# A perceiver kernel: another order of the passes in two cross attentions, and other engines for three PSUM copies

## The chip, the cores and the metric

The kernel runs on one core of a Trainium2 chip. The metric is the device time of one launch in microseconds (us), the median of three runs.

## The reference

Twelve sublayers add to a residual `x` of 16 batches x 64 tokens x 256. The change touches the code that computes the fourth and the tenth, cross attentions of 16 heads of width 16 over a context of 1601 rows of 128 for each batch. The fourth is shown; the tenth is the same without the biases.

```python
qh = (q @ Wq + bq).reshape(B, LQ, HEADS, D_K).transpose(0, 2, 1, 3)   # q = layernorm(x)
kh = (k @ Wk + bk).reshape(B, LKV, HEADS, D_K).transpose(0, 2, 1, 3)  # k = v = ctx_512
vh = (v @ Wv + bv).reshape(B, LKV, HEADS, D_K).transpose(0, 2, 1, 3)
scores = jnp.einsum('bhqd,bhkd->bhqk', qh, kh) / np.sqrt(D_K)
attn = jax.nn.softmax(scores, axis=-1)
out = jnp.einsum('bhqk,bhkd->bhqd', attn, vh)
return out.transpose(0, 2, 1, 3).reshape(B, LQ, D_MODEL) @ Wo + bo
```

## The kernel before

Both attentions call `head_attention` (L2037 to L2440), the fourth sublayer with `first` set. It is one block in which every engine runs its own list of instructions, with semaphores between them. The 1601 keys of a batch are 13 tiles of up to 128 keys (the last has 65), taken two at a time: `turns` is 7 units for a batch, `total` is 112 units for 16 batches. The units are pipelined by hand. In cycle `t` TensorE computes, in this order (L2291 to L2310):

- `scores_turned(t)` (L2237): the shifted scores of unit t with the keys on the partitions. Four matmuls put minus the row maximum into four PSUM banks (L2243), 32 small ones add keys x queries (L2252). ScalarE then takes the exponentials, `exps` (L2321).
- `values(t + 10)` (L2210, matmuls L2216): the value projection of a later unit, into the one "side" bank. VectorE copies it out, `values_out` (L2397, with a bias L2400).
- `weighted(t - 1, 0)` (L2257, matmuls L2272): the first key tile of the unit before, exponentials x values, into bank 7.
- `scores(t + 8)` (L2220, matmuls L2231): the scores of a later unit with the queries on the partitions, into four banks. VectorE reduces each of the four to its maxima, `block_max` (L2372).
- `keys(t + 12)` (L2199, matmuls L2206): key projection, into the side bank. ScalarE copies it out, `keys_out` (L2330).
- `weighted(t - 1, 1)`: the second key tile.

Some passes come once a batch. `max_turned` (L2282) transposes the row maxima into the side bank in cycle 7b - 1, at its end, and VectorE makes the shift out of it (`shift_rows`, L2385), which `scores_turned` of the next cycle needs. `sums_spread` (L2288) spreads the softmax sums into the side bank in cycle 7b + 12; ScalarE copies them (`sums_out`, L2341), VectorE inverts them (L2405) and multiplies (L2407). With `first` set, `context(n)` (L2196) also transposes the context, in four of the seven cycles of a batch, at the end of the cycle, and ScalarE copies it out (`context_out`, L2349). The second call reads the turned context from memory instead.

Two things set who waits for whom. Banks 0 to 5 are a ring: `scores_turned` and `scores` each take the next four banks, and ahead of its first matmul each waits until all four have been read by their last reader (`wait_fill`). Since the two passes share six banks, `scores_turned(t + 1)` needs the last two banks that `scores_turned(t)` filled and the first two that the `scores` pass of cycle t filled. The side bank is single: `wait_side` waits until the fill before it, in the order of the list `due`, has been taken. VectorE's list in a cycle is `values_out`, `block_max`, `row_max` (L2379, once a batch), `shift_rows`, `normal_out`.

In cycles -13 to -1 only the passes of later units exist (the lead-in); from cycle 100 on keys, values and scores end one after another.

Of the kernel before, what the change touches and what calls it, by code (L numbers as in the profile page):

```python
# [34 lines left out]
BATCH, SEQ, DIM = 16, 64, 256  # L35
# [2001 lines left out]
def head_attention(core, room, Q, made, wv, biased, wo, wo_rows, oT, scale):  # L2037
# [31 lines left out]
    filled, cleared, inverted = core.semaphore("constants_ready"), core.semaphore("wo_cleared"), core.semaphore("row_scale_ready")  # L2069
    landed, stored = core.semaphore("weights_landed"), core.semaphores("context_stored", 2)  # L2070
    cycles = range(-c_lead, total + 6)
# [25 lines left out]
    turn_at, out_at, spread_at = -1, 7, 12  # L2097
    fill_no, act_no, dve_no, taken_by = {}, {}, {}, []
    for t in cycles:
# [3 lines left out]
        if unit(t + k_lead) is not None:  # L2103
            due.append(("keys", t + k_lead))
        if (b := at_batch(t, turn_at)) is not None:
            due.append(("turn", b))
        if (b := at_batch(t, spread_at)) is not None:
            due.append(("spread", b))
        if (n := context_part(t)) is not None:
            due.append(("context", n))  # L2110
        for fill in due:
            fill_no[fill] = len(taken_by)
            count, by = (dve_no, side_dve) if fill[0] in ("values", "turn") else (act_no, side_act)
            count[fill] = len(count)
            taken_by.append((by, count[fill]))
# [19 lines left out]
    with ExitStack() as own:  # L2135
# [11 lines left out]
        with nc.Block() as block:  # L2147
            @block.sync
            def _(sp):
# [5 lines left out]
                for b in range(BATCH):  # L2155
                    if first:
                        sp.wait_ge(side_act.sem, side_act.at(act_no["context", b * turns + context_fills - 1] + 1))
# [19 lines left out]
            def _(pe):  # L2177
# [6 lines left out]
                def wait_context(b, to):  # L2184
                    if first:
                        pe.wait_ge(side_act.sem, side_act.at(act_no["context", b * turns + to // 512] + 1))
                    else:
                        pe.wait_ge(room.landed[b % 2].sem, room.landed[b % 2].at(room.per_batch * (b // 2 + 1)))
# [68 lines left out]
                def weighted(t, n):  # L2257
                    b, j = divmod(t, turns)
                    if n == len(tiles_of(j)):
                        return  # L2260
                    if n == 0:
                        if j == 0 and b >= 1:
                            pe.wait_ge(o_taken.sem, o_taken.at(b))
                        pe.wait_ge(side_dve.sem, side_dve.at(dve_no["values", t] + 1))
                        pe.wait_ge(exp_done.sem, exp_done.at(4 * t + 4))
                    kt = 2 * j + n
                    kk = keys_of[kt]
                    for c in range(DC):
                        for a in range(2):
                            g = 2 * c + a  # L2270
                            for i in range(groups):
                                last = nc.tensor.matmul(PS[32 * i:32 * i + wide, out_bank, g * SEQ:(g + 1) * SEQ],  # L2272
                                                        V[0:kk, b % 2, kt, 8 * a + 4 * c + i, :],
                                                        probs[0:kk, t % ring, i, n, c, a * SEQ:(a + 1) * SEQ],
                                                        start=(kt == 0 and g == 0), stop=(kt == KT - 1), skip_group_check=True)
                    if n == len(tiles_of(j)) - 1:
                        last.then_inc(av_done.sem, 1)
# [35 lines left out]
            def _(act):  # L2313
# [25 lines left out]
                def sums_out(b):  # L2339
                    act.wait_ge(side_ready.sem, side_ready.at(fill_no["spread", b] + 1))  # L2340
                    nc.scalar.copy(inverse[:, b % 2, :], PS[:, side, 0:4 * SEQ]).then_inc(side_act.sem, 1)  # L2341

                def context_out(n):
                    b, j = divmod(n, turns)
                    cols = min(512, KEYS - 512 * j)
                    if j == 0 and b >= 2:
                        act.wait_ge(stored[b % 2].sem, stored[b % 2].at(16 * (b // 2)))
                    act.wait_ge(side_ready.sem, side_ready.at(fill_no["context", n] + 1))
                    nc.scalar.copy(room.y[b % 2][:, 512 * j:512 * j + cols], PS[:, side, 0:cols]).then_inc(side_act.sem, 1)  # L2349

                nc.scalar.activation(warm[:], core.ident[0:1, 0:1], ACT.Exp)
                for t in cycles:
                    if unit(t) is not None:
                        exps(t)
                    if unit(t + k_lead) is not None:
                        keys_out(t + k_lead)
                    if (b := at_batch(t, spread_at)) is not None:
                        sums_out(b)
                    if (n := context_part(t)) is not None:
                        context_out(n)  # L2360
                    if (b := at_batch(t, out_at)) is not None:
                        weighted_out(b)
# [771 lines left out]
```

## Time and profile before

| | |
|---|---|
| median of three runs | 5930.26 us (5925.66 to 5937.99) |
| the profiled execution: its own time, its span | 5930.26 us, 5928.5 us |
| TensorE, VectorE, ScalarE, GpSimd busy, share of the span | 85%, 55%, 36%, 16% |
| mean granted TensorE clock | 0.893 |
| first call, 2055 to 2790 us: TensorE, VectorE, ScalarE busy | 665.2, 379.6, 320.4 of 735 us |
| second call, 4765 to 5460 us: the same | 631.1, 373.6, 293.5 of 695 us |
| the middle of the first call, 2105 to 2700 us: TensorE busy, granted clock | 557.6 of 595 us, 1.00 |

A granted clock of 1.00 is 2.4 GHz and one of 0.50 is 1.2 GHz. PE is TensorE, DVE is VectorE, ACT is ScalarE. The time outside the two calls belongs to the other ten sublayers.

### The profile page before, as it was taken

What the parts mean: (1) busy time and instruction counts of PE and PEld (TensorE: products, weight loads), DVE (VectorE), ACT (ScalarE), POOL (GpSimd) and SP (SyncE); (2) the same over time, 40 slices, a digit from 0 to 9 for tenths busy, and PEclk for the clock granted to TensorE, in tenths of its full rate; (3) what the DMA queues carried; (4) which work ended last, traced back from release to release, by engine and by line L of the source; (5) the groups of instructions that cost most, each with busy time, mean ns of one, the idle gap of its engine ahead of it and who ended that gap; (6) DMA issues with size and microseconds to landing.
All of it is one profiled execution on the core that took longest, in us unless ns stands there. A gap on an engine that the chain in (4) does not pass through costs nothing. (4 is left out here: it accounts for less than half of the span.)

```text
span 5928.5 us, 114734 instructions
## 1 busy us (share of the span) xinstructions
PE 5020.8 (85%) x45710; PEld 3724.4 (63%) x45710; DVE 3277.9 (55%) x5626; ACT 2125.8 (36%) x3979; POOL 954.6 (16%) x423
## 2 busy tenths in 40 slices
PE   6879999987599899997756899986579989997877
PEld 4658888874489655555212788875159945555465
DVE  5367777762644455554699433354943355554453
ACT  1245555541155344443221333242024434443121
POOL 0022222100012000000365122142512200000200
PEclk8889999998599899999766899998779989999885
DMA  1010000001111111110010111033311010000020
GB/s 56 27 34 21 14 21 14 14 18 32 38 50 50 29 46 36 45 32 26 36 45 33 65 42 42 21 83 68 92 43 43 28 35 19 25 25 31 29 66 29
DMA packets 193278, 222.86 MB, mean 38 GB/s; under 512 B 44787, under 2 KB 166468, under 8 KB 184676
## 3 DMA queue, kind: packets, MB, share of 16 engines
q1 hardware_dynamic: 188772, 208.54, 11.3%
q10 hardware_dynamic: 4096, 8.40, 0.6%
q8 instruction: 313, 5.13, 0.4%
q14 instruction: 97, 0.79, 0.0%
HBM read 170.09 MB, written 15.34 MB: 31 GB/s over the span
## 5 line engine op out<-in xcount | busy, mean ns | idle before, releaser
L2372 DVE TENSOR_REDUCE block_max<-PS 128x1 f32<-128x512 f32 (+1 forms) x896 | 505.7, 628 | 203.6 <-PE PS L2231 203.6
L1632 PE MATMUL PS<-input_part,part_up 128*128 128x512 f32 x2304 | 552.1, 392 | 18.4 <-DVEq L1713 8.6
L1645 PEld LDWEIGHTS PS<-part_down,hidden_part 128*128 128x128 f32 x4608 | 548.6, 188 | 2.1
L1645 PE MATMUL PS<-part_down,hidden_part 128*128 128x256 f32 x4608 | 549.1, 281 | 0.0
L2321 ACT ACTIVATE probs_turned<-PS 128x512 f32<-128x512 f32 (+1 forms) x896 | 435.0, 571 | 314.6 <-PE PS L2252 314.6
L1632 PEld LDWEIGHTS PS<-input_part,part_up 128*128 128x128 f32 x2304 | 434.3, 189 | 110.3 <-DVEq L1713 9.3
L1685 ACT ACTIVATE hidden<-PS,b 128x512 f32<-128x512 f32 x384 | 265.0, 690 | 650.6 <-PE PS L1632 636.1
L844 PE MATMUL PS<-context_turned,queries 128*128 128x512 f32 x1728 | 411.9, 382 | 25.2 <-issue 18.5
L876 PE MATMUL PS<-probs_turned,context_part 128*128 128x256 f32 (+2 forms) x3120 | 409.2, 286 | 3.7 <-DVE weighted L953 3.7
L1721 DVE TENSOR_TENSOR hidden_part<-hidden,hidden_part 128x512 fp32r<-128x512 f32 x384 | 293.8, 774 | 182.9 <-ACT hidden_part L1675 182.1
L905 ACT CAST probs_turned<-PS 128x512 fp32r<-128x512 f32 x576 | 261.9, 511 | 358.6 <-PE PS L856 358.6
L876 PEld LDWEIGHTS PS<-probs_turned,context_part 128*128 128x128 f32 (+1 forms) x3120 | 382.7, 191 | 4.4 <-DVE probs_turned L919 4.3
L2630 POOL TENSOR_TENSOR fresh<-zT,b_all 128x1024 f32<-128x1024 f32 x64 | 214.4, 3350 | 988.7 <-DMA c_all<-bc_turned 850.7
L919 DVE TENSOR_TENSOR probs_turned<-PS,probs_turned 128x512 fp32r<-128x512 f32 x576 | 311.0, 582 | 97.4 <-ACT probs_turned L905 95.5
L844 PEld LDWEIGHTS PS<-context_turned,queries 128*128 128x128 f32 x1728 | 311.0, 196 | 85.7 <-issue 21.9
L2663 PE MATMUL PS<-prod,ident 128*128 128x512 f32 x256 | 208.4, 961 | 150.4 <-DVE prod L2649 150.4
L2272 PEld LDWEIGHTS PS<-probs_turned,values 128*17 128x17 f32 x13312 | 194.8, 97 | 189.6 <-issue 185.5
L911 ACT ACTIVATE probs<-PS,minus_max 128x1024 f32<-128x1024 f32 (+1 forms) x288 | 268.7, 935 | 87.6 <-DVE minus_max L964 86.7
L1552 POOL TENSOR_TENSOR part_up<-raw_up,part_up 128x2048 fp32r<-128x2048 f32 x24 | 110.4, 4600 | 1176.2 <-ACT part_up L1669 646.2
L1745 DVE SCALAR_TENSOR_TENSOR acc<-PS,gates,acc 128x256 f32<-128x256 f32 x192 | 92.2, 484 | 368.5 <-PE PS L1645 368.5
L959 DVE TENSOR_REDUCE row_max<-PS 128x1 f32<-128x1024 f32 (+1 forms) x288 | 272.7, 982 | 41.8 <-PE PS L844 41.3
L2644 DVE TENSOR_TENSOR_SCAN state<-decay,fresh 128x1024 f32<-128x1024 f32 x64 | 281.4, 4396 | 8.8 <-POOL fresh L2630 8.8
(427 smaller groups left out, 8391.6 us busy)
## 6 DMA issues: line engine op xcount, KB each, us to landing
context_rows<-in_ctx SPq DMA_DIRECT2D x40, 768.0 KB
raw_up<-in_L_ffn_W SPq DMA_DIRECT2D x16, 1024.0 KB, 4.8
raw_down<-in_L_ffn_W SPq DMA_DIRECT2D x16, 1024.0 KB, 4.8
ctx_turned<-context_turned SPq DMA_DIRECT2D x16, 800.5 KB, 4.8
context_turned<-ctx_turned SPq DMA_DIRECT2D x16, 800.5 KB
b_all<-bc_turned SPq DMA_DIRECT2D x16, 512.0 KB, 3.6
c_all<-bc_turned SPq DMA_DIRECT2D x16, 512.0 KB, 4.7
raw_up<-in_L_ffn_wg_w SPq DMA_DIRECT2D x8, 1024.0 KB, 4.8
```

What stands on the lines that cost most here:

```text
L844: last = nc.tensor.matmul(S[:, 512 * j:512 * j + cols], qs[a][:, v, p * P:(p + 1) * P], yT[b][:, v, 512 * j:512 * j + cols], start=(m == 0 ...
L876: last = nc.tensor.matmul(O_ps, yp[a][0:kk, u, k, :], probsT[b][0:kk, par, k, :], start=(k == 0 and m == 0), stop=(k == KT - 1 and m == 2))
L911: nc.scalar.activation(probs[:, local % 2, cols], S[:, cols], ACT.Exp, bias=bias[:, local % 2:local % 2 + 1], scale=scale, accum_out=total ...
L919: nc.vector.tensor_tensor(rest, bank, lead, ALU.subtract).then_inc(t_dve.sem, 1)
L959: nc.vector.tensor_reduce(top[:, q, half:half + 1], S[:, cols], AX_X, ALU.max).then_inc(step.sem, 1)
L1632: last = nc.tensor.matmul(PS[:, k % ring + 2 * x, :], bank.parts[name][a][:, c, f * P:(f + 1) * P], h[b][:, c, half * 512:(half + 1) * 512 ...
L1645: last = nc.tensor.matmul(PS[:, 4 + t % outs, 0:DIM], aT[a][:, f, t * P:(t + 1) * P], bank.parts["down"][b][:, f, :], start=(f == 0 and m ...
L1685: nc.scalar.activation(a32[:, k % depth, :], PS[:, k % ring, :], func, bias=b1s[:, bass.ds(e, 1), k % FC:k % FC + 1].squeeze(1)).then_inc( ...
L1721: nc.vector.tensor_tensor(hidden_part(1, k), a32[:, k % depth, :], hidden_part(0, k), ALU.subtract).then_inc(a_split.sem, 1)
L2321: nc.scalar.activation(probs[0:kk, t % ring, i, 0:many].rearrange("p k c s -> p (k c s)"), PS[0:kk, (st_fill(t) + i) % banks, 0:many * 2 * ...
L2372: nc.vector.tensor_reduce(part[:, b % 2, chunks[0]:chunks[-1] + 1, i, u // 2], bank, AX_X, ALU.max).then_inc(max_done.sem, 1)
L2644: nc.vector.tensor_tensor_scan(state[:, c % 2, :], decay[:, c % 2, :], fresh[:, c % 2, :], 0.0, ALU.mult, ALU.add).then_inc(h_ready.sem, 1)
```

## The change

The side bank is now used in the order values, turn (row maxima), spread (sums), keys, context. The row maxima are turned right behind `values`; the two halves of `weighted` run together behind that; the sums are spread in cycle 7b + 8 in place of 7b + 12, right behind `weighted`; then `keys`, and `scores` behind `keys`; `context` stays last. VectorE inverts the spread sums out of PSUM itself, where ScalarE copied them first, and it copies the turned context too. Its list in a cycle is `values_out`, `shift_rows`, `normal_out`, `block_max`, `row_max`, `context_out`. ScalarE copies the weighted sum (`weighted_out`) ahead of `keys_out` in place of behind it. The loop has three cycles less at its end. The number of matmuls, their shapes, the banks and the lead of each pass stay.

```diff
-    cycles = range(-c_lead, total + 6)
+    cycles = range(-c_lead, total + 3)
...
-    turn_at, out_at, spread_at = -1, 7, 12
+    turn_at, spread_at = -1, 8
...
             due.append(("values", t + v_lead))
-        if unit(t + k_lead) is not None:
-            due.append(("keys", t + k_lead))
         if (b := at_batch(t, turn_at)) is not None:
             due.append(("turn", b))
         if (b := at_batch(t, spread_at)) is not None:
             due.append(("spread", b))
+        if unit(t + k_lead) is not None:
+            due.append(("keys", t + k_lead))
...
-            count, by = (dve_no, side_dve) if fill[0] in ("values", "turn") else (act_no, side_act)
+            count = act_no if fill[0] == "keys" else dve_no
...
-                def weighted(t, n):
+                def weighted(t):
                     b, j = divmod(t, turns)
+                    if j == 0 and b >= 1:
+                        pe.wait_ge(o_taken.sem, o_taken.at(b))
+                    pe.wait_ge(side_dve.sem, side_dve.at(dve_no["values", t] + 1))
+                    pe.wait_ge(exp_done.sem, exp_done.at(4 * t + 4))
+                    for n, kt in enumerate(tiles_of(j)):
...
                         values(t + v_lead)
+                    if (b := at_batch(t, turn_at)) is not None:
+                        max_turned(b)
                     if unit(t - 1) is not None:
-                        weighted(t - 1, 0)
+                        weighted(t - 1)
+                    if (b := at_batch(t, spread_at)) is not None:
+                        sums_spread(b)
+                    if unit(t + k_lead) is not None:
+                        keys(t + k_lead)
                     if unit(t + s_lead) is not None:
                         scores(t)
-                    if unit(t + k_lead) is not None:
-                        keys(t + k_lead)
-                    if unit(t - 1) is not None:
-                        weighted(t - 1, 1)
-                    if (b := at_batch(t, turn_at)) is not None:
-                        max_turned(b)
-                    if (b := at_batch(t, spread_at)) is not None:
-                        sums_spread(b)
                     if (n := context_part(t)) is not None:
                         context(n)
...
                         exps(t)
+                    if (b := at_batch(t, spread_at - 1)) is not None:
+                        weighted_out(b)
                     if unit(t + k_lead) is not None:
                         keys_out(t + k_lead)
-                    if (b := at_batch(t, spread_at)) is not None:
-                        sums_out(b)
-                    if (n := context_part(t)) is not None:
-                        context_out(n)
-                    if (b := at_batch(t, out_at)) is not None:
-                        weighted_out(b)
...
                 def normal_out(b):
-                    dve.wait_ge(side_act.sem, side_act.at(act_no["spread", b] + 1))
-                    nc.vector.reciprocal(inverse[:, b % 2, :], inverse[:, b % 2, :]).then_inc(inverted.sem, 1)
-                    dve.wait_ge(inverted.sem, inverted.at(b + 1))
+                    dve.wait_ge(side_ready.sem, side_ready.at(fill_no["spread", b] + 1))
+                    nc.vector.reciprocal(inverse[:, b % 2, :], PS[:, side, 0:4 * SEQ]).then_inc(side_dve.sem, 1)
+                    dve.wait_ge(side_dve.sem, side_dve.at(dve_no["spread", b] + 1))
...
+                def context_out(n):
+                    b, j = divmod(n, turns)
+                    cols = min(512, KEYS - 512 * j)
+                    if j == 0 and b >= 2:
+                        dve.wait_ge(stored[b % 2].sem, stored[b % 2].at(16 * (b // 2)))
+                    dve.wait_ge(side_ready.sem, side_ready.at(fill_no["context", n] + 1))
+                    nc.vector.tensor_copy(room.y[b % 2][:, 512 * j:512 * j + cols], PS[:, side, 0:cols]).then_inc(side_dve.sem, 1)
...
                         values_out(t + v_lead)
+                    if (b := at_batch(t, turn_at)) is not None:
+                        shift_rows(b)
+                    if (b := at_batch(t, spread_at)) is not None:
+                        normal_out(b)
                     if unit(t + s_lead) is not None:
                         block_max(t)
                         if (t + s_lead) % turns == turns - 1:
                             row_max((t + s_lead) // turns)
-                    if (b := at_batch(t, turn_at)) is not None:
-                        shift_rows(b)
-                    if (b := at_batch(t, spread_at)) is not None:
-                        normal_out(b)
+                    if (n := context_part(t)) is not None:
+                        context_out(n)
```

## Rows read from the trace of the kernel before

**Rows 1.** Windows view: stretch, length, busy PE, PEld, DVE, ACT, POOL, PEclk, DMA share, GB/s.

```profile
4830.00:5400.00 570.00, 536.44 (x10676) 325.58 (x10678) 322.41 (x559) 254.77 (x534) 0.00 (x0) 1.00 0.07 21
```

**Rows 2.** Timeline of TensorE, one cycle of the second call: start, length, engine, line.

```profile
5129.06 0.51 PE L2243 MATMUL PS<-minus_max,ones_wide 32*128 32x512 f32 x4
...
5130.39 1.13 PE L2216 MATMUL PS<-L_xattn_Wv,context_turned 128*128 128x256 f32 x4
5131.45 0.64 PE L2272 MATMUL PS<-probs_turned,values 128*17 128x64 f32 x32
5132.02 1.14 PE L2231 MATMUL PS<-keys_turned,queries 32*128 32x512 f32 x8
5133.09 1.13 PE L2206 MATMUL PS<-context_turned,wk 128*128 128x512 f32 x2
5134.15 0.64 PE L2272 MATMUL PS<-probs_turned,values 128*17 128x64 f32 x32
```

**Rows 3.** The same timeline, the short and the once-a-batch passes.

```profile
5137.68 0.67 PE L2231 MATMUL PS<-keys_turned,queries 32*128 32x65 f32 x16
...
5140.18 0.67 PE L2288 MATMUL PS<-weighted,sum_spread 128*128 128x256 f32 x2 [0.21 <-ACT keys_turned L2330]
5140.78 0.39 PE L2243 MATMUL PS<-minus_max,ones_wide 32*128 32x256 f32 x4
...
5141.54 1.13 PE L2216 MATMUL PS<-L_xattn_Wv,context_turned 128*128 128x256 f32 x4
...
5146.15 0.30 PE L2282 MATMUL PS<-ident,row_max 128*128 128x128 f32 x1 [0.21 <-ACT keys_turned L2330]
5147.44 0.50 PE L2243 MATMUL PS<-minus_max,ones_wide 32*128 32x512 f32 x4 [0.99 <-DVE minus_max L2385]
...
5188.15 0.50 PE L2243 MATMUL PS<-minus_max,ones_wide 32*128 32x512 f32 x4 [0.99 <-DVE minus_max L2385]
```

**Rows 4.** Timeline of TensorE, one batch of the first call.

```profile
2396.86 0.50 PE L2243 MATMUL PS<-minus_max,ones_wide 32*128 32x512 f32 x4 [0.99 <-DVE minus_max L2385]
...
2414.17 0.63 PE L2196 MATMUL PS<-ident,context_rows 128*128 128x128 f32 x4 [0.21 <-ACT keys_turned L2330]
...
2439.90 0.51 PE L2243 MATMUL PS<-minus_max,ones_wide 32*128 32x512 f32 x4 [0.99 <-DVE minus_max L2385]
```

**Rows 5.** Timeline of the second call near its end, TensorE and VectorE.

```profile
5417.75 0.64 PE L2272 MATMUL PS<-probs_turned,values 128*17 128x64 f32 x32
5417.88 2.48 DVE L2372 TENSOR_REDUCE block_max<-PS 128x1 f32<-128x512 f32 x4 [2.90 <-PE PS L2231]
...
5419.31 0.51 PE L2243 MATMUL PS<-minus_max,ones_wide 32*128 32x512 f32 x4 [0.92 <-DVE block_max L2372]
...
5424.61 1.09 PE L2272 MATMUL PS<-probs_turned,values 128*17 128x64 f32 x64
```

**Rows 6.** Groups by line and form, VectorE, second call: busy, mean ns, idle before.

```profile
L2397 DVE COPY values<-PS 128x512 f32<-128x512 f32 x96 | 66.3, 691 | 150.1 <-PE PS L2216 150.1
L2405 DVE RECIPROCAL row_scale<-row_scale 128x256 f32<-128x256 f32 x16 | 28.1, 1753 | 45.1 <-ACT row_scale L2341 45.1
```

**Rows 7.** Timeline of TensorE and a window, lead-in of the first call.

```profile
2093.99 0.30 PE L2282 MATMUL PS<-ident,row_max 128*128 128x128 f32 x1 [0.78 <-ACT keys_turned L2330]
2095.28 0.60 PE L2243 MATMUL PS<-minus_max,ones_wide 32*128 32x512 f32 x4 [0.99 <-DVE minus_max L2385]
...
2095.00:2100.00 5.00, 4.72 (x48) 3.42 (x48) 0.84 (x2) 2.07 (x4) 0.00 (x0) 0.66 0.00 0
```

**Rows 8.** Timeline of TensorE, lead-in of the second call.

```profile
4791.49 1.40 PE L2206 MATMUL PS<-context_turned,wk 128*128 128x512 f32 x2
...
4821.70 0.50 PE L2243 MATMUL PS<-minus_max,ones_wide 32*128 32x512 f32 x4 [0.99 <-DVE minus_max L2385]
```

**Rows 9.** Waits, second call: us in total, times, longest.

```profile
PEld PS L2272 <- issue: 93.3, 180, 1.5
PEld PS L2206 <- issue: 69.0, 91, 1.0
```

More of the change, by code:

```diff
@@ L2068, in head_attention @@
     norm_done = core.semaphore("out_taken")
[L2069 removed]
+    filled, cleared = core.semaphore("constants_ready"), core.semaphore("wo_cleared")
     landed, stored = core.semaphore("weights_landed"), core.semaphores("context_stored", 2)
[L2071 removed]
+    cycles = range(-c_lead, total + 3)
     def tiles_of(j):
@@ L2112, in head_attention @@
             fill_no[fill] = len(taken_by)
-            count, by = (dve_no, side_dve) if fill[0] in ("values", "turn") else (act_no, side_act)
+            count = act_no if fill[0] == "keys" else dve_no
             count[fill] = len(count)
-            taken_by.append((by, count[fill]))
+            taken_by.append((side_act, count[fill]) if fill[0] == "keys" else (side_dve, count[fill]))
     def st_fill(t):
@@ L2156, in _ @@
                     if first:
-                        sp.wait_ge(side_act.sem, side_act.at(act_no["context", b * turns + context_fills - 1] + 1))
+                        sp.wait_ge(side_dve.sem, side_dve.at(dve_no["context", b * turns + context_fills - 1] + 1))
                         sp.dma_start(core.dram["ctx_turned"][b], room.y[b % 2][:]).then_inc(stored[b % 2].sem, 16)
@@ L2185, in wait_context @@
                     if first:
-                        pe.wait_ge(side_act.sem, side_act.at(act_no["context", b * turns + to // 512] + 1))
+                        pe.wait_ge(side_dve.sem, side_dve.at(dve_no["context", b * turns + to // 512] + 1))
                     else:
@@ L2255, in scores_turned @@
                     last.then_inc(st_ready.sem, 1)
-                def weighted(t, n):
+                def weighted(t):
                     b, j = divmod(t, turns)
[L2259 to L2277, printed above, removed]
@@ new lines, in weighted @@
+                    if j == 0 and b >= 1:
[3 more added lines that the diff above has]
+                    for n, kt in enumerate(tiles_of(j)):
+                        kk = keys_of[kt]
+                        for c in range(DC):
+                            for a in range(2):
+                                g = 2 * c + a
+                                for i in range(groups):
+                                    last = nc.tensor.matmul(PS[32 * i:32 * i + wide, out_bank, g * SEQ:(g + 1) * SEQ],
+                                                            V[0:kk, b % 2, kt, 8 * a + 4 * c + i, :],
+                                                            probs[0:kk, t % ring, i, n, c, a * SEQ:(a + 1) * SEQ],
+                                                            start=(kt == 0 and g == 0), stop=(kt == KT - 1), skip_group_check=True)
@@ L2279, in max_turned @@
+                    last.then_inc(av_done.sem, 1)
                 def max_turned(b):
@@ L2337, in weighted_out @@
                     nc.scalar.copy(O[:, b % 2, :], PS[:, out_bank, 0:4 * SEQ]).then_inc(o_taken.sem, 1)
[L2339 to L2349, printed above, removed]
                 nc.scalar.activation(warm[:], core.ident[0:1, 0:1], ACT.Exp)
@@ L2429, in head_attention @@
     side_dve.passed(len(dve_no))
-    for s in (top_ready, o_taken, norm_done, inverted):
+    for s in (top_ready, o_taken, norm_done):
         s.passed(BATCH)
```

## Prediction

> **What bounds the kernel now.** I read the windows view of the two calls first. In the middle of the second call TensorE is busy 536.4 of 570 us at a granted clock of 1.00, VectorE 322.4, ScalarE 254.8 [rows 1]; the first call is alike (the table above). So both calls are paced by TensorE's list, a microsecond saved on ScalarE is worth nothing, and a wait put into TensorE's list is paid in full. Next comes TensorE's timeline, for the step of each pass: from its start to the start of the next where nothing is waited for (a step is about 0.07 us less than the busy time, since ends overlap). The reader is to see scores_turned 1.33, values 1.06, half of weighted 0.57, scores 1.07, keys 1.06, and again 0.57 [rows 2]: 5.66 us, without a gap. The short forms take 0.60 (scores) and 0.76 (scores_turned), the spread 0.60, the turn 0.30 [rows 3]; for short keys and values I take 0.60 too. Last come the waits between the marks of a batch: 40.71 us in the second call [rows 3], 43.04 us in the first [rows 4]. The second holds 37.9 us of steps (6 full and one short of each pass, 13 halves of weighted), so only 2.8 us of a batch are waits. That is all that better placement can give.
>
> **The ring wait, the largest term.** Scores now comes last, so scores_turned of the next cycle, which needs the first two banks of that scores pass, follows it at once. Before, keys and half of weighted (1.06 + 0.57 = 1.63 us) lay between. How long the banks take is shown where keys is missing, at the end of the call: scores ends its step at 5417.75, block_max starts 0.13 later, and scores_turned starts at 5419.31, released by block_max [rows 5]. That is 1.56 us after the step, so the old cover of 1.63 was just enough and the new one is nothing. I take 1.57. It fits its parts: 0.13, two of four reductions of 0.69 each that start 0.60 apart, 0.14 to release. For the short scores (130 columns in place of 512) I estimate 0.76. A batch has six full waits and one short: 6 x 1.57 + 0.76 = 10.2 us. VectorE is free when scores ends, so the wait isn't longer either.
>
> **The side bank.** Two fills in a row cost the copy between them. A VectorE copy of 128x512 takes 0.69 [rows 6]; with 0.11 to start and 0.14 to release, the next fill can start 0.94 after values. Full weighted covers that; after the last tile of a batch weighted is a single half (0.57) and 0.37 shows, and the turn stands directly behind values, so 0.94 shows once. Turn and weighted then cover shift_rows, and the old 0.99 + 0.21 around the turn [rows 3] is gone; it is in the 2.8. The spread is taken by the reciprocal, 1.75 us [rows 6], and keys now waits for it: 0.67 busy + 1.75 + 0.14 less the step of 0.60 is 1.96 us a batch. Before, ScalarE's copy freed the bank and the reciprocal was nobody's wait. I take the reciprocal out of PSUM as long as out of SBUF. The Trainium skill ("Perfetto Trace Analysis", Optimizing Scalar/DVE Operations) has an access overhead for VectorE of some 125 ns on PSUM against 60 on SBUF; by it the 32 reciprocals would add 2 us in all, and no row here shows the pair.
>
> **Weighted in one piece** gives back: 64 matmuls take 1.09 us [rows 5] where two groups of 32 take 2 x 0.64 less the overlap of 0.07, 1.21. I take 0.12 a unit, 0.72 a batch.
>
> **Sum for a batch of the second call.** Cycles of 7.02, 9.20, 7.10, 6.64, 7.10, 5.82 and 7.78 us, that is 37.9 - 0.7 + 10.2 + 0.37 + 0.94 + 1.96 = 50.7 (rounded steps), against 40.7: +9.95.
>
> **First call.** Each of three full context passes (0.56 us of step [rows 4]) lies inside the ring wait, so it is hidden. But its copy is now on VectorE, queued behind all four reductions: 0.14 + 2.48 [rows 5] + 0.69 + 0.14 = 3.45 us after scores, and values waits for it, where scores_turned ends at 1.57 + 1.32 = 2.89. That is 0.56 three times and about 0.07 for the short one: 1.75. So 50.66 + 1.75 = 52.4 against 43.0: +9.37. From below, with the copy hidden, it is 24 us less over the call.
>
> **Both calls.** Fourteen batches have all passes: 139 and 131 us. The two further units with all passes add 5.0 a call (+1.4 and +3.6). Batch 0 lacks the spread, -1.7; cycles 100 and 101 +0.6; in the last cycles the exponentials pace both orders and the end is about 0.5 us shorter. That makes 143 and 135.
>
> **Lead-in.** Without scores_turned the cycle is shorter and values_out sits behind block_max: 2.62 (all four reductions) + 0.69 + 0.14 + keys 1.06 + scores 1.07 = 5.58 us, where seven cycles and the turn took 30.2 before [rows 8], some 4 each. From the end of scores in cycle -8 to scores_turned(0) I sum 39.1 us with the short passes, against those 30.2: +9. In the first call the context copies stand in the same queue (7.58 us a cycle), before and after are both longer, and I get +10.6 in the same way. Together +19.5. Moved DMAs: the context stores wait for VectorE's copy, at most a few us later, and loads are due eleven cycles later, so nothing. Without clock effects the sum is 143 + 135 + 19 = 297 us.
>
> **The clock.** In this trace it fell once where TensorE had waited 0.78, turned (0.30), and waited 0.99: the granted clock of the next 5 us was 0.66 [rows 7], which is (1 - 0.66) x 5 = 1.7 us lost. In the steady batches, with 0.21, the turn and 0.99 [rows 3, 4], it stayed at 1.00 [rows 1]. The new waits of 1.57 stand alone with 4 us of work around them, and I take them as harmless. The 1.96 at the spread is above what made it fall, with a 1.57 soon behind: 28 places, half of them at 1.6 gives 22 us, bounds 0 and 45. In the lead-ins single waits of 2.4 to 2.9 us stand in each of 7 cycles: 14 x 1.6 = 22, bounds 0 and 30. So +44, and 5928.5 + 297 + 44 = 6270 for the span. The profiled execution's own time is 1.8 us above its span and equals the median, so I forecast 6271 us.
>
> **Rivals.**
> - *The clock stays up.* Every single wait forecast is short, and in rows 3 waits of 1 us leave it alone; against it stands rows 7. Time: 5930 + 297 = 6227. The Trainium skill ("TensorE: Matmul & The Clock Gate", Why this matters for your kernels) warns only of idle gaps longer than any that I forecast; by that rule this rival would hold, and the trace's own fall in rows 7 speaks against it.
> - *The clock falls in ordinary cycles.* If one wait of 1.57 is enough, some 140 more cycles lose 1.6 us: +224, about 6495. For it: 1.57 is near the 1.77 of rows 7. Against it: those came within 2.1 us.
> - *The ring wait is not met,* since reductions free the banks sooner than I read. Then in the second call a batch stays level (40.5) and in the first the context copies still hold values (+5.5 a batch): 77 + 19 + some 5, near 6040. Against it: rows 5 shows the same release without cover.
> - *Faster, by adjacency.* The weight loader waits for issue 93.3 us ahead of weighted and 69.0 ahead of keys in the second call alone [rows 9], 325 us in both. If that were time lost at every change of pass and the new order gave it back, the kernel would reach 5930 + 297 - 325, about 5900. It decides only from 297 of 325, 91% of it. Against it: in rows 2 the matmuls follow without a gap, so the loader idles beneath them.
>
> **Chances and range.** My forecast with some clock loss 0.60, the clock up 0.20, the clock falling widely 0.08, the ring wait missing or mostly hidden 0.08, adjacency 0.02, something else 0.02. The range goes from below the clock-up case, with the context copy and part of the side-bank waits hidden, to the upper clock bounds and some 40 us more for falls in ordinary cycles: 6190 to 6370. A difference of 0.2% (12 us) is what a measurement of this kernel can tell from none. Faster 0.03, within it 0.02, slower 0.95.
>
> **What would show it.** A wait of scores_turned (its first matmuls) for block_max in nearly every cycle, 1.5 us long, some 250 to 290 us over both calls; waits of keys for the reciprocal near 2 us, 28 times; of values for the context copy near 0.6, over 40 times; the turn waiting 0.9 for values_out. TensorE's busy time unchanged but for the clock, its waits in the calls up by nearly 300 us, and everything outside the calls unchanged. A steady cycle of 5.7 us instead of 7.1 would sink the forecast.

## The result, and the profile after

| | before | changed |
|---|---|---|
| median of four runs | 5929.33 us (5925.66 to 5937.99) | 6323.26 us (6313.21 to 6334.17) |
| the profiled execution: its own time, its span | 5930.26 us, 5928.5 us | 6328.03 us, 6326.3 us |
| mean granted TensorE clock | 0.893 | 0.875 |

The change makes the kernel slower by 6.6%: the ratio is 1.0662 (95% interval 1.0638 to 1.0686), 394 us, where 341 were forecast. The profiled span grew by 398 us, and 387 of them lie in the two calls; 2 of the other 11 lie ahead of the first call, 8 between the calls and 1 behind them. I measured each call on TensorE's timeline: the lead-in from its first scores to the first `scores_turned`, the steady part from there to the last spread.

| us | first: lead-in | first: steady | second: lead-in | second: steady |
|---|---|---|---|---|
| before | 37.6 | 660.8 | 32.2 | 628.5 |
| changed | 61.2 | 812.0 | 51.2 | 821.9 |
| more | 23.6 | 151.2 | 19.0 | 193.4 |
| forecast, with the clock | 21.6 | 146 | 20 | 154 |

(Forecast: 135 for the first call's steady part and 143 for the second's, with 11 each for the clock; 10.6 and 9 for the lead-ins, likewise.) So three of the four are within 5 us, and the steady part of the second call is 39 us longer than forecast. The windows view of these four stretches (length, busy PE, PEld, DVE, ACT, POOL, granted clock) tells where to look, with the two lead-ins of the kernel before behind them:

```profile
2057.00:2119.60 62.60, 43.30 (x130) 17.10 (x130) 23.64 (x44) 4.53 (x9) 0.00 (x0) 0.61 0.10 26
2120.00:2930.00 810.00, 632.03 (x12187) 399.22 (x12187) 374.40 (x653) 276.80 (x577) 0.00 (x0) 0.96 0.10 28
4975.00:5025.00 50.00, 35.56 (x115) 13.09 (x107) 21.58 (x40) 3.93 (x8) 0.00 (x0) 0.67 0.05 17
5025.00:5845.00 820.00, 627.16 (x12033) 396.04 (x12034) 347.07 (x596) 277.24 (x578) 0.00 (x0) 0.92 0.05 15
...
2057.00:2095.00 38.00, 28.34 (x132) 11.60 (x131) 23.97 (x43) 6.51 (x13) 0.00 (x0) 0.94 0.16 44
4790.00:4821.00 31.00, 24.45 (x117) 9.62 (x109) 23.03 (x41) 4.53 (x9) 0.00 (x0) 0.97 0.08 27
```

TensorE is now busy 627 of 820 us in the second call, where it was 536 of 570 [rows 1], and the clock that stood at 1.00 is 0.96 and 0.92. The waits view names what it waits for (total us, times, longest), first the second call, then the first:

```profile
PE PS L2243 <- DVE block_max L2350: 146.1, 105, 1.8
PE PS L2206 <- DVE row_scale L2383: 27.2, 14, 1.9
PE PS L2278 <- DVE values L2375: 12.3, 14, 0.9
PE PS L2206 <- DVE values L2375: 5.1, 15, 0.9
...
PE PS L2243 <- DVE block_max L2350: 114.8, 105, 1.5
PE PS L2206 <- DVE row_scale L2383: 27.2, 14, 1.9
PE PS L2216 <- DVE context_turned L2395: 13.4, 34, 0.4
PE PS L2278 <- DVE values L2378: 12.2, 14, 0.9
PE PS L2206 <- DVE values L2378: 5.1, 15, 0.9
```

In the order of the rows: `scores_turned` for the ring, in nearly every cycle; `keys` for the reciprocal, 1.94 us each time; the turn for `values_out`; `keys` for `values_out` after the last tile; in the first call `values` for the context copy. All five were forecast and none is missing; the last is smaller than forecast, 34 waits of 0.4 in place of over 40 near 0.6. Before, the largest single item of TensorE's waits was 16.0 us in the steady part of the second call.

The timeline of TensorE through a spread of the second call, and two ordinary cycles behind it (start, length, line; the bracket is the wait before it and what ended it). Between the spread and `keys` the reciprocal runs on VectorE:

```profile
5303.22 0.70 PE L2284 MATMUL PS<-weighted,sum_spread 128*128 128x256 f32 x2
...
5305.86 0.91 PE L2206 MATMUL PS<-context_turned,wk 128*128 128x65 f32 x4 [1.94 <-DVE row_scale L2383]
5306.70 2.09 PE L2231 MATMUL PS<-keys_turned,queries 32*128 32x512 f32 x8
5310.29 0.80 PE L2243 MATMUL PS<-minus_max,ones_wide 32*128 32x512 f32 x4 [1.50 <-DVE block_max L2350]
5310.86 1.94 PE L2252 MATMUL PS<-queries,keys_turned 32*128 32x128 f32 x32
...
5314.73 1.81 PE L2269 MATMUL PS<-probs_turned,values 128*17 128x64 f32 x64
...
5326.79 0.51 PE L2243 MATMUL PS<-minus_max,ones_wide 32*128 32x512 f32 x4 [1.50 <-DVE block_max L2350]
...
5331.25 1.14 PE L2231 MATMUL PS<-keys_turned,queries 32*128 32x512 f32 x8
5333.89 0.50 PE L2243 MATMUL PS<-minus_max,ones_wide 32*128 32x512 f32 x4 [1.50 <-DVE block_max L2350]
...
5342.50 0.30 PE L2278 MATMUL PS<-ident,row_max 128*128 128x128 f32 x1 [0.88 <-DVE values L2375]
```

The ordinary cycle takes 5333.89 - 5326.79 = 7.10 us, as forecast, and it was 5.66 [rows 2]. Behind the spread the same passes run at half speed: scores 2.09 where an ordinary cycle takes 1.14, the four wide matmuls of `scores_turned` 0.80 in place of 0.51, the 64 of `weighted` 1.81 in place of 1.09. The windows view of the ten microseconds there shows the lower level of the clock, 1.2 GHz:

```profile
5306.00:5316.00 10.00, 8.50 (x102) 5.72 (x106) 3.35 (x6) 2.41 (x6) 0.00 (x0) 0.50 0.01 2
```

From one spread to the next most batches of the second call take 54.64 us. What they take at full clock an experiment shows below: 50.64. So such a fall costs 4.0 us, and all 14 spreads of this call have a fall. Not all are alike: the lower level lasts 10.2 us in 11 of them, 6.8 in two (batches of 53.50 and 53.35 us) and 3.4 in one (52.22 us). In the first call 4 of 14 spreads have none. This is one of those, with the same 1.94:

```profile
2293.08 0.63 PE L2206 MATMUL PS<-context_turned,wk 128*128 128x65 f32 x4 [1.94 <-DVE row_scale L2383]
...
2294.71 0.66 PE L2196 MATMUL PS<-ident,context_rows 128*128 128x128 f32 x4
2296.28 0.51 PE L2243 MATMUL PS<-minus_max,ones_wide 32*128 32x512 f32 x4 [0.92 <-DVE block_max L2350]
...
2298.07 1.10 PE L2216 MATMUL PS<-L_xattn_Wv,context_turned 128*128 128x256 f32 x4 [0.40 <-DVE context_turned L2395]
```

Here a context pass fills part of the ring wait, 0.92 is left of 1.50, and `values` waits 0.40 for VectorE's copy. Two of the four batches without a fall take 51.95 and 51.96 us and two 52.8 and 52.9, those with one mostly 53.9: a fall costs some 2 us here. Two things make it cheaper than the 4.0. The lower level lasts 6.8 us in nine of the ten (3.4 in the other), not 10.2; and a slower TensorE waits less for the same copies (behind a fall the ring wait of 0.92 is 0.43 to 0.64, and the wait of 0.40 is gone). The second accounts for some 0.8: falls of the same 6.8 us cost 2.7 and 2.9 in the second call. The two stretches of 6.8 us, first call and second:

```profile
2186.30:2193.10 6.80, 6.36 (x52) 4.07 (x44) 3.08 (x5) 1.79 (x4) 0.00 (x0) 0.50 0.01 2
...
5469.90:5476.70 6.80, 5.88 (x96) 4.79 (x100) 2.66 (x5) 2.06 (x4) 0.00 (x0) 0.50 0.01 2
```

Rows from the lead-in of the first call, where passes at half speed are the rule (its granted clock was 0.61):

```profile
2076.97 2.04 PE L2216 MATMUL PS<-L_xattn_Wv,context_turned 128*128 128x256 f32 x4 [2.25 <-DVE context_turned L2395]
2079.89 2.04 PE L2206 MATMUL PS<-context_turned,wk 128*128 128x512 f32 x2 [0.88 <-DVE values L2378]
```

### The profile page after: what moved, and what is told of

Same layout as the page of the kernel before. It is cut to its first block and busy times, and to the rows that moved or that the text cites. A ratio compares the mean times of both kernels' runs of the same rounds, so it can differ in the third digit from the quotient of the medians.

```text
span 6326.3 us, 114698 instructions
## 1 busy us (share of the span) xinstructions
PE 5129.6 (81%) x45710; PEld 3796.8 (60%) x45710; DVE 3313.3 (52%) x5690; ACT 2080.8 (33%) x3883; POOL 954.7 (15%) x423
## 3 DMA queue, kind: packets, MB, share of 16 engines
q1 hardware_dynamic: 188772, 208.54, 10.6%
## 5 line engine op out<-in xcount | busy, mean ns | idle before, releaser
L2206 PE MATMUL PS<-context_turned,wk 128*128 128x512 f32 (+1 forms) x512 | 257.0, 598 | 96.5 <-DVE row_scale L2383 54.4
L2243 PE MATMUL PS<-minus_max,ones_wide 32*128 32x512 f32 (+1 forms) x896 | 116.8, 504 | 263.2 <-DVE block_max L2350 260.9
L2216 PE MATMUL PS<-L_xattn_Wv,context_turned 128*128 128x256 f32 (+1 forms) x832 | 271.6, 452 | 27.5 <-DVE context_turned L2395 24.4
```

Source lines behind the costliest of these rows:

```text
L2216: last = nc.tensor.matmul(PS[0:kk, side, n * DIM:(n + 1) * DIM], room.y[b % 2][:, kt * P:kt * P + kk], wv[:], start=True, stop=True)
```

## The experiments

Each is the changed kernel or the kernel before with one edit. The kernel before was timed on the same chips, 5930 to 5932 us. The columns behind the ratio are steady part and granted clock of the two calls in the profiled execution.

| | median us (range) | ratio to before, 95% | first call | second call |
|---|---|---|---|---|
| the change | 6323.26 (6313.21 to 6334.17) | 1.0662, 1.0638 to 1.0686 | 812.0, 0.96 | 821.9, 0.92 |
| scores_before_keys | 6021.34 (6017.65 to 6039.72) | 1.0159, 1.0139 to 1.0179 | 708.1, 0.98 | 678.1, 0.97 |
| half_the_columns | 6150.89 (6142.45 to 6161.55) | 1.0375, 1.0358 to 1.0393 | 736.7, 0.98 | 751.8, 0.95 |
| scores_last_alone | 6334.98 (6314.05 to 6340.69) | 1.067, 1.0649 to 1.0692 | 828.5, 0.96 | 828.0, 0.96 |
| work_in_the_wait | 6261.79 (6258.33 to 6267.82) | 1.0557, 1.054 to 1.0575 | 789.8, 1.00 | 789.4, 0.97 |
| sums_by_scalar | 6223.21 (6211.71 to 6235.99) | 1.0497, 1.0475 to 1.0519 | 775.2, 1.00 | 767.0, 0.98 |
| context_by_scalar | 6310.2 (6303.76 to 6318.65) | 1.0642, 1.0626 to 1.0657 | 807.2, 0.95 | 822.6, 0.92 |
| both_by_scalar | 6205.82 (6188.24 to 6217.99) | 1.0471, 1.0456 to 1.0487 | 770.4, 0.98 | 763.0, 0.99 |
| turn_early | 5903.3 (5895.1 to 5916.19) | 0.9957, 0.9944 to 0.997 | 655.5, 1.00 | 623.0, 1.00 |
| turn_and_sums_early | 5895.24 (5880.7 to 5908.22) | 0.994, 0.9928 to 0.9953 | 654.8, 1.00 | 1.00; its last spread is in an earlier cycle |

### The place of scores

**scores_before_keys**, the changed kernel with two passes exchanged:

```diff
-                    if unit(t + k_lead) is not None:
-                        keys(t + k_lead)
                     if unit(t + s_lead) is not None:
                         scores(t)
+                    if unit(t + k_lead) is not None:
+                        keys(t + k_lead)
```

> The changed kernel with one thing put back: TensorE runs scores ahead of keys. Theory (the ring wait is the largest cost): keys, 1.06 us, again lies between scores and the next scores_turned, so that wait is near 0.5 us in place of 1.5, the wait for the reciprocal is covered by scores (0.9 in place of 1.94), and no clock fall follows it. Per batch about 42.6 us in the second call (54.3 now) and 45 in the first (53.5 now), lead-ins near those of the kernel before: about 6000 us, some 320 below the changed kernel and 70 above the kernel before. Rival (the copies moved to VectorE are the cost, the place of scores is not): above 6200 us.

It took 6021.34 us: 302 of the 394 us are gone. In the profile 284 of them lie in the calls (248 in the steady parts, 36 in the lead-ins); the rest lies in code that the edit does not touch. The first row below is the ring wait of an ordinary cycle, 1.50 less the 1.06 of `keys` that now lies over it; the others are a spread:

```profile
5219.73 0.51 PE L2243 MATMUL PS<-minus_max,ones_wide 32*128 32x512 f32 x4 [0.45 <-DVE block_max L2350]
...
5287.53 0.63 PE L2206 MATMUL PS<-context_turned,wk 128*128 128x65 f32 x4 [0.87 <-DVE row_scale L2383]
5289.19 0.56 PE L2243 MATMUL PS<-minus_max,ones_wide 32*128 32x512 f32 x4 [1.03 <-DVE block_max L2350]
5289.50 1.96 PE L2252 MATMUL PS<-queries,keys_turned 32*128 32x128 f32 x32
```

The exchange also covers the reciprocal with `scores`: the wait for it is 0.87 in place of 1.94, and the clock rises from 0.92 to 0.97 in the second call. It had been expected that the falls would go, and they did not: 13 of 14 spreads of the second call still have one, now behind waits of 0.87 and 1.03, and 6 of 14 of the first, behind 0.87 and 0.52. They are shorter, 3.4 us at the lower level, and cost 1.6 us in the second call (44.4 us a batch; the one without takes 42.75). So what is gone is most of the ring wait, and more than half of what the clock cost at the spreads, by the shorter falls.

**half_the_columns** lets the reductions read half as much and leaves the order as it is:

```diff
-... .rearrange("p (c s) -> p c s", s=cols)
+... .rearrange("p (c s) -> p c s", s=cols)[:, :, 0:min(cols, 256)]
```

> The changed kernel, but each block_max reduces only the first 256 of 512 columns, so the row maxima are taken over part of the keys. Theory (scores_turned waits for the first two of four reductions): with 0.42 for one reduction and 0.33 between starts the wait is 0.13 + 0.33 + 0.42 + 0.14 = 1.02 after the step where it is 1.57, 0.55 less in six cycles of seven: 92 us less over 168 places, and more if clock falls go too: 6160 to 6235 us. Rival (the wait has a fixed length that does not come from the reductions): no change.

6150.89 us, 172 less than the change and 9 below the range that was expected. The ring wait fell from 1.50 to 0.97 (the first row below), so its length is set by VectorE's reductions, as it must be if the release of the banks is what `scores_turned` waits for. The wait of 1.94 stayed, and behind it the clock still fell in 13 of 14 spreads of the second call and in 5 of the first, for 3.4 or 6.8 us in most:

```profile
5208.60 0.51 PE L2243 MATMUL PS<-minus_max,ones_wide 32*128 32x512 f32 x4 [0.97 <-DVE block_max L2350]
...
5214.64 0.63 PE L2206 MATMUL PS<-context_turned,wk 128*128 128x65 f32 x4 [1.94 <-DVE row_scale L2383]
...
5217.50 0.80 PE L2243 MATMUL PS<-minus_max,ones_wide 32*128 32x512 f32 x4 [0.95 <-DVE block_max L2350]
5218.06 1.94 PE L2252 MATMUL PS<-queries,keys_turned 32*128 32x128 f32 x32
```

**scores_last_alone** comes from the other side: the kernel before, with `scores(t)` moved behind the second half of `weighted`, the turn and the spread, and nothing else.

```diff
-                    if unit(t + s_lead) is not None:
-                        scores(t)
                     if unit(t + k_lead) is not None:
                         keys(t + k_lead)
...
                     if (b := at_batch(t, spread_at)) is not None:
                         sums_spread(b)
+                    if unit(t + s_lead) is not None:
+                        scores(t)
```

> The kernel before with one thing moved: scores stands behind the second half of weighted, the turn and the spread (context stays last), and nothing else changes: engines, weighted in two halves, the spread in cycle 7b + 12. Theory: the ring wait of 1.57 comes back in full (10.2 us a batch), keys waits 0.37 for values_out behind the single half (2.6), and the old waits of 2.3 a batch go: 10.5 us a batch in the second call, 7.8 in the first where context passes lie in the ring wait, so 256 us, and 15 to 40 us more in the lead-ins with their clock falls: 6200 to 6225 us, with the clock at 1.00 in the middle of the calls since no wait of 2 us stands there. Rival (the cost needs the other parts of the change too): below 6100 us.

6334.98 us, 110 to 135 more than expected: the move alone costs as much as the whole change. VectorE's list still has `shift_rows` behind `block_max`, and `block_max` is now late, so the shift that `scores_turned` needs waits for all four reductions. TensorE's rows:

```profile
5299.86 1.14 PE L2231 MATMUL PS<-keys_turned,queries 32*128 32x512 f32 x8
5304.12 0.80 PE L2243 MATMUL PS<-minus_max,ones_wide 32*128 32x512 f32 x4 [3.12 <-DVE minus_max L2385]
```

VectorE's rows at the same place:

```profile
5301.06 2.48 DVE L2372 TENSOR_REDUCE block_max<-PS 128x1 f32<-128x512 f32 x4 [3.46 <-PE PS L2231]
5303.47 0.60 DVE L2385 TENSOR_SCALAR minus_max<-PS,pair_sel 128x128 fp32r<-128x128 f32 x2
```

The clock falls behind the 3.12 too (0.80 for the four wide matmuls that take 0.50 elsewhere). There are also waits of `keys` for `values_out`, 0.30 in five cycles of a batch and 0.88 in a sixth, since half of `weighted` is too short a cover; these had been expected, at 2.6 us a batch. The changed kernel's trace has neither the 3.12 nor the waits of `keys` but the one of 0.30 a batch: its `shift_rows` stands ahead of `block_max`, and `weighted` in one piece lies between `values` and `keys`. So by the traces those two parts of the change repair what its main part would break; no run has either of them alone. The order of the passes is the cause of the loss.

### The clock behind the spread

**work_in_the_wait** gives TensorE a scores pass whose result nothing uses, between the spread and `keys`, so that the wait for the reciprocal is 1.07 us shorter and the work longer by as much.

```diff
...
                         sums_spread(b)
+                        if unit(t + s_lead) is not None:
+                            scores(t, False)
```

> The changed kernel with the eight matmuls of the scores pass issued one more time in each spread cycle, between the spread and keys, into the banks that the real scores pass then overwrites. They fill 1.07 of the 1.94 us in which TensorE waits for the reciprocal; all waits and their ends stay. Theory (idle time at this place lets the clock fall, for 3.6 us a batch in the second call and 1.6 in the first): the clock stays at 1.00 there and the time falls by about 73 us to 6250, with more work issued. Rival (the lower clock has another cause, or the wait itself is the cost): no change, 6323 us, or slower.

6261.79 us: 61 us faster with 28 passes more. If the clock had nothing to do with it the time would be the same. The timeline at a spread where it stayed up:

```profile
5259.67 0.70 PE L2285 MATMUL PS<-weighted,sum_spread 128*128 128x256 f32 x2
5260.30 1.14 PE L2231 MATMUL PS<-keys_turned,queries 32*128 32x512 f32 x8
5262.31 0.63 PE L2206 MATMUL PS<-context_turned,wk 128*128 128x65 f32 x4 [0.87 <-DVE row_scale L2386]
...
5265.51 0.50 PE L2244 MATMUL PS<-minus_max,ones_wide 32*128 32x512 f32 x4 [1.50 <-DVE block_max L2353]
```

In the profile 55 us of the gain lie in the steady parts. From spread to spread this batch takes 50.64 us, and every batch of the first call 51.96 to 51.98 us, with the clock at 1.00. The added pass lies inside the old wait, so these are the lengths of the changed kernel's batches without the clock. In the second call 8 of 14 spreads still have a fall, of 6.8 or 3.4 us, where all 14 had one. They keep some 19 of the 73 us that were expected to go.

**sums_by_scalar** lets ScalarE copy the spread sums, as before, and VectorE invert the copy; the place of the spread stays.

```diff
...
+                    nc.scalar.copy(inverse[:, b % 2, :], PS[:, side, 0:4 * SEQ]).then_inc(side_act.sem, 1)
...
-                    nc.vector.reciprocal(inverse[:, b % 2, :], PS[:, side, 0:4 * SEQ]).then_inc(side_dve.sem, 1)
+                    nc.vector.reciprocal(inverse[:, b % 2, :], inverse[:, b % 2, :]).then_inc(inverted.sem, 1)
```

> The changed kernel, but ScalarE again copies the spread sums out of the side bank and VectorE inverts the copy; the order of the passes stays. Theory (the 1.94 us wait for the reciprocal is what lets the clock fall, and the fall costs 73 us in all): keys waits about 0.6, which is 37 us less over 28 places, and the falls at the spread go with it, 73 us more: about 6213 us. Rival (the ordinary waits of 1.5 us let the clock fall anyway): 37 us less only, about 6286 us, with the granted clock of the middle of the second call still near 0.92.

6223.21 us, 100 less than the change, within 10 us of the theory that has the clock in it and 63 from the other. The wait of `keys` is 0.55. Behind it the ring wait is 1.75, since the reciprocal now ends later and holds up the reductions, and in 8 of 14 batches of the second call (none of the first) the clock falls there, but for less time, 3.4 us:

```profile
5243.06 0.63 PE L2206 MATMUL PS<-context_turned,wk 128*128 128x65 f32 x4 [0.55 <-ACT row_scale L2335]
...
5246.51 0.51 PE L2243 MATMUL PS<-minus_max,ones_wide 32*128 32x512 f32 x4 [1.75 <-DVE block_max L2356]
5246.81 1.85 PE L2252 MATMUL PS<-queries,keys_turned 32*128 32x128 f32 x32
```

A batch with such a fall takes 51.1 us and one without 49.49: 1.6 us, the price that the prediction used. The changed kernel's own second call has one of this size beside its eleven of 4.0: the price goes with how long the lower level lasts.

### The copies

**context_by_scalar** and **both_by_scalar** put the context copy back on ScalarE, the second with the sums as well (the diff of the reciprocal is the one above).

```diff
...
-                    nc.vector.tensor_copy(room.y[b % 2][:, 512 * j:512 * j + cols], PS[:, side, 0:cols]).then_inc(side_dve.sem, 1)
...
+                    nc.scalar.copy(room.y[b % 2][:, 512 * j:512 * j + cols], PS[:, side, 0:cols]).then_inc(side_act.sem, 1)
```

> The changed kernel, but ScalarE copies the turned context again, as before the change; the order of the passes stays. Theory: the copy no longer queues behind the four reductions on VectorE, so the 0.40 us wait of values goes, three times a batch in the first call (17 us), and some 2 us in each of three or four lead-in cycles: about 25 us less, 6298 us, all of it in the first call. Rival (the copy was hidden in the ring wait): within 12 us of the changed kernel.

> The changed kernel with both copies back on ScalarE (sums and context), so that only the order of the passes and the cycle of the spread differ from the kernel before. Theory: the two effects add: 110 + 25 us less, about 6188 us; what is left over the kernel before, some 260 us, is the order alone. Rival (engines are most of it): below 6050 us.

The context copy alone is worth 13 us (6310.2), between the 25 expected and the rival's 12 or less; the ranges of the two kernels' runs overlap. In the profile 14 of them are the first lead-in (47.3 in place of 61.2) and 5 the steady part. Its fast batches do take 50.65 where the change has 51.95, which would be 1.3 a batch, but three others take 55.35 to 58.87, with waits put down to issue (one of 3.3 us); what those are I did not settle. Both together give 117 us (6205.82), about 100 and 13: the effects add. What is left over the kernel before, 276 us, comes with the order of the passes: with both copies on their old engine 70% of the loss stays.

### What else was in it

**turn_early** is the kernel before with the turn ahead of `scores` (behind the first half of `weighted`) and `shift_rows` ahead of `block_max`. **turn_and_sums_early** also spreads at 7b + 8 in the second call.

```diff
...
+                    if (b := at_batch(t, turn_at)) is not None:
+                        max_turned(b)
                     if unit(t + s_lead) is not None:
                         scores(t)
...
-    turn_at, out_at, spread_at = -1, 7, 12
+    turn_at, out_at, spread_at = -1, 7, 12 if first else 8
```

> The kernel before with one change: the turn of the row maxima stands between the first half of weighted and scores, and VectorE makes the shift ahead of block_max. Theory: the turn waits 0.37 for values_out where it and its successor waited 0.28 + 0.99, so 0.9 a batch less, 32 batches, and no clock fall at the end of the lead-ins (1.7 each): about 32 us less, 5898 us. Rival (values_out is late and the turn holds scores up as long): within 12 us of the kernel before.

> As the one with the early turn, and in the second call alone the sums are spread in cycle 7b + 8 in place of 7b + 12, still at the end of the cycle and copied by ScalarE. There keys is short and the next scores_turned waits for block_max, so the spread's 0.60 us covers that wait (0.41) and its own wait for keys_out (0.28) goes: 0.7 a batch less, 14 batches: some 10 us below the early turn, 5888 us. Rival (the reciprocal then holds values_out up on VectorE): no gain or a loss of some us.

5903.3 us, ratio 0.9957, and 5895.24 us, ratio 0.994: both faster than the kernel before by half a per cent, the second with the lowest median of this study, though their intervals overlap. In turn_early the wait of 0.99 for the shift is gone, but the turn now waits 1.01 for `values_out`, which stands on VectorE behind the reciprocal of the cycle before:

```profile
5134.11 1.75 DVE L2405 RECIPROCAL row_scale<-row_scale 128x256 f32<-128x256 f32 x1 [1.76 <-ACT row_scale L2341]
...
5136.24 0.69 DVE L2397 COPY values<-PS 128x512 f32<-128x512 f32 x1
5137.07 0.30 PE L2282 MATMUL PS<-ident,row_max 128*128 128x128 f32 x1 [1.01 <-DVE values L2397]
```

So the steady parts gave only 5.3 and 5.5 us in the profile, where 32 were expected in all (0.25 a batch, and the fall of the clock at the end of each lead-in, which is gone), and yet the median is 27 us lower. Some 18 us of the profiled execution's gain lie behind the second call, in code that the edit does not touch (460.3 us from the end of the second call to the end of the kernel, 478.3 before); that stretch is between 460 and 479 us in the kernels of this study without regard to their order. Why, stays open, and of this kernel's 27 us only the 11 in the calls are shown to come from its edit.

turn_and_sums_early moves the reciprocal of the second call away from there, and its turn waits 0.30:

```profile
5117.89 0.30 PE L2282 MATMUL PS<-ident,row_max 128*128 128x128 f32 x1 [0.30 <-DVE values L2397]
```

A batch of the second call takes 39.08 us where turn_early's takes 40.45: 1.37 less, twice the 0.7 expected, and 19 us over the call. The two profiled executions differ by only 10 us, since the stretch behind the second call is 19 us longer here. So the early turn and the early spread, which are parts of the change, both gain where `scores` keeps its place and ScalarE the copy: 11 us in the calls, and 19 more.

## Why the prediction was right, and where it was off

- **The ring wait** was the largest term, 10.2 us a batch from 1.57 and 0.76. The waits have 1.50 and 0.71; counted from step to step, as in the prediction, the first is 5333.89 - 5331.25 - 1.07 = 1.57, since the busy time is 0.07 above the step. The mechanism is shown three times: it shrinks by 1.05 with `keys` over it, by 0.53 with shorter reductions, and comes alone with the order.
- **The side bank**: 1.96 for the reciprocal, 0.94 for the turn and 0.37 after the last tile; the waits are 1.94, 0.88 and 0.30, each again without the 0.07 or so between step and busy time. The first was 0.08 short (from the start of the spread to that of `keys` 2.64, where the forecast has 0.60 + 1.96), the other two were exact.
- **Weighted in one piece**: 64 matmuls take a step of 1.02, and the sum of a batch without the clock was 50.66: work_in_the_wait shows 50.64.
- **The context copy** was priced at 0.56 three times a batch, and `values` waited 0.40: 1.3 us a batch where I had 1.75, 7 us over the call. From the end of scores (2294.71 in the rows of the first call) `values` starts 3.36 us later, where I had 3.45, and TensorE would have been ready after 2.96, where I had 2.89. The copy itself took what VectorE's copies of that size took before, 0.68 against 0.69. The groups of VectorE by form (count, busy, mean ns, idle before):

```profile
L2395 DVE COPY context_turned<-PS 128x512 f32<-128x512 f32 x45 | 30.5, 678 | 0.0
L2383 DVE RECIPROCAL row_scale<-PS 128x256 f32<-128x256 f32 x16 | 28.1, 1758 | 35.1 <-PE PS L2284 35.1
```

- **Lead-ins**: +19.5 and 22 for the clock; measured 42.6 in all. The parts fit less surely than the sum. The term took 14 single falls of 1.6; the trace has the clock at the lower level for most of both lead-ins. TensorE's busy time in them grew by 15 and 11 us with the same passes, so by the trace the clock's part is at most 26.
- **The clock at the spread is the step that failed**, by its size. The sum took the waits, the places and the direction right, and this term too small. The term was 22 us (half of 28 places at 1.6, bounds 0 and 45). Measured are 24 of 28 places. In the second call a batch takes 54.29 on average in place of 50.64, 14 x 3.65 = 51 us; in the first 53.48 in place of 51.95, 14 x 1.53 = 21 us. That is 72 us, above the term's own upper bound of 45. The price of 1.6 was read at a fall [rows 7] where the clock was back after 3.4 us; sums_by_scalar has that kind. Behind 1.94 with a ring wait of 1.50 on either side it stayed low for 10.2 us in 11 of 14 places. The prediction also says that the clock fell once in the trace of before; it fell at the end of both lead-ins (at 2095.6 and 4822.8 us), for 3.4 us each, so the price rested on one kind of fall.

With these in place the second call sums to 143 + 51 = 194 us against 193.4 measured, and the first to 135 - 7 + 21 = 149 against 151.2. That the first call's forecast of 146 came so near is in part luck: 10 us too little for the clock and 7 too much for the context copy. The lead-ins give 43. The last 11 us lie outside the calls, where the eleven kernels of this study differ by 27 us in their profiles with the same code; they can't be put down to the change.

**The rivals.** *The clock stays up* (6227): no, 0.96 and 0.92 in the steady parts, and work_in_the_wait gains 61 us by work alone. The Trainium skill ("TensorE: Matmul & The Clock Gate", Why this matters for your kernels) warns of idle gaps longer than any in these steady parts; the trace does not agree with it as a guard, for the clock fell where the longest wait was 1.94 us. *The clock falls in ordinary cycles* (6495): no, the rows at 5326.79 and 5333.89 have waits of 1.50 and full speed between. *The ring wait is not met* (6040; its own terms sum to 6031): no, 146.1 and 114.8 us of it. *Adjacency* (5900): no; the matmuls of the new order follow one another with the steps they had.

## What to carry to other kernels

In an in-order pipeline over a ring of banks, the passes between a fill and the reuse of its first bank are cover: here 1.63 us of cover over a release that takes 1.57 kept 1.5 us out of every cycle, and exchanging two passes was worth some 284 us in the calls, nearly 5% of the kernel. Before moving a pass, read from the rows how long its banks take to come free and what lies over that; before moving a copy to the engine that feeds the critical one, read what stands ahead of it in that engine's list, and do the same for a long operation such as the reciprocal: what stands behind it waits. A wait has a second price where the clock is near falling, and a short piece of work put into it can tell whether that price is being paid.

## What the runs showed of the hardware

- The clock fell behind a wait of 1.94 us in 24 of 28 places and not in the other 4, with the same waits around them in the trace of the first call. It fell without so long a wait too: in scores_before_keys behind 0.87 and 1.03 in 13 of 14 places of the second call. Waits of 1.50 once in every cycle of 7.10 us left it at 1.00. Why one spread has a fall and the next has none I did not find.
- Once down, it stayed down for 3.4, 6.8 or 10.2 us in these steady parts. In the second call of the change these cost 1.6, 2.7 to 2.9 and 4.0 us; 6.8 us cost some 2 in the first call, where shorter waits took part of it back.
- The reciprocal of 128x256 takes 1758 ns out of PSUM and 1753 out of SBUF [rows 6]. The Trainium skill ("Perfetto Trace Analysis", Optimizing Scalar/DVE Operations) has VectorE's access overhead at some 125 ns on PSUM and 60 on SBUF; the measured difference is 5 ns, so here it made next to no difference where the operand stood.
